# Issuing all table clears of a graph layer from SyncE, in six parts with loads between them

## What was changed

SyncE issues all 72 grains: 26 of the first table, then the loads that stood there before, then up to grain 42 in all (the last 10 of the first table and 6 of the second), and the rest of the second in parts of 6, 8, 10 and 6, each after the loads of one of the steps 4 to 7. ScalarE issues none, and its wait for the first table goes. No waits are added for the grains.

```diff
-LATER_CLEARS = (0, 0, 0, 14, 12, 10, 0, 0)
-LOADS_AT = 26
+CLEARS_TO = (26, 42, 48, 56, 66, 72)
...
             sp.wait_ge(consts, 1)
-            for i in range(GRAINS):
-                if i == LOADS_AT:
-                    load_x(AHEAD + 4, 0, True)
-                    load_edges(2, 0, True)
-                    load_x(AHEAD + 5, 1, True)
-                sp.dma_start(grain(0, i), zero).then_inc(table_zeroed[0], 16)
+            def clears(part):
+
+                for i in range(CLEARS_TO[part - 1] if part else 0, CLEARS_TO[part]):
+                    t, i = divmod(i, GRAINS)
+                    sp.dma_start(grain(t, i), zero).then_inc(table_zeroed[t], 16)
+
+            clears(0)
+            load_x(AHEAD + 4, 0, True)
+            load_edges(2, 0, True)
+            load_x(AHEAD + 5, 1, True)
+            clears(1)
...
-            with sp.Fori(1, PARK) as k:
+            for i in range(4):
+                step(1, i)
+                clears(i + 2)
+            with sp.Fori(2, PARK) as k:
                 for i in range(4):
                     step(k, i)
...
-            def clear(s):
-
-                if LATER_CLEARS[s] and not sum(LATER_CLEARS[:s]):
-                    act.wait_ge(table_zeroed[0], 16 * GRAINS)
-                    nc.scalar.nop(nofuse=True)
-                for j in range(LATER_CLEARS[s]):
-                    act.dma_start(grain(1, sum(LATER_CLEARS[:s]) + j), zero).then_inc(table_zeroed[1], 16)
-
...
             for s in range(8):
-                clear(s)
                 step(s // 4, s % 4, first=(s < 4))
```

More of the change, by code:

```diff
@@ L56, in build_kernel @@
     assert 4 * PARK + AHEAD - 2 == IN_Z and NC - AHEAD - 4 * XEND == 2
-    assert GRAINS == sum(LATER_CLEARS) and AHEAD % 4 == 0 and XEND + 2 == LOOPS
+    assert 2 * GRAINS == CLEARS_TO[-1] and AHEAD % 4 == 0 and XEND + 2 == LOOPS
     assert AHEAD <= IN_Z // 2 and (IN_Z // 2 + AHEAD) * COLS <= IN_Z * COLS - GRAIN * ROW
```

## The computation

```python
h = relu(layernorm(x))
sums   = segment_sum(edge_attr, src, 100000)        # 50000 x 64 -> 100000 x 64
counts = segment_sum(ones, src, 100000)
v_e = sums / maximum(counts, 1)
comb = concatenate([h, v_e, global_attr[0] for every node], axis=1)
out = batchnorm(relu(comb @ W1 + b1), g1, bt1)
out = batchnorm(relu(out  @ W2 + b2), g2, bt2)
out = batchnorm(relu(out  @ W3 + b3), g3, bt3)
return x + out
```

## Where the time went without the edit

| | before |
|---|---|
| median of 3 runs | 1366.6 us (1363.48 to 1367.62) |
| profiled execution | 1364.53 us, span 1362.2 us |
| PE / DVE / ACT / POOL busy | 942.3 / 925.8 / 732.8 / 722.7 us |
| largest share of the chain that ended last | POOL `edge_sums` L535, 24% |
| ScalarE's clears in that chain (ACTq L1006) | 3% |
| SyncE's clears in that chain (SPq L378) | 3% |
| DMA | 248.48 MB, 182 GB/s over the span |

### Profiler output for the unedited kernel

The page is one execution under the profiler, slowest core; times in us unless marked ns, Lnnn a source line. Parts: engine busy times, 40 slices in busy tenths (PEclk is TensorE's granted clock), DMA queues, the critical chain, the costliest instruction groups (busy, mean ns, idle before and its releaser), DMA issues.

```text
span 1362.2 us, 22287 instructions
## 1 busy us (share of the span) xinstructions
PE 942.3 (69%) x5190; PEld 655.8 (48%) x5190; DVE 925.8 (68%) x3460; ACT 732.8 (54%) x1672; POOL 722.7 (53%) x494
## 2 busy tenths in 40 slices
PE   2404487786777888787888866177777687775674
PEld 1303365565656666566666645055555421215553
DVE  4603478787778778787877753077887589895554
ACT  7403477676776777677677732022222267677800
POOL 5011278888888888888888888744445300000000
PEclk9855657767777666767666675589999889896666
DMA  8999956556556665566677653399788600006999
GB/s 319 406 352 396 350 93 125 103 95 114 108 103 99 114 111 95 109 135 134 138 149 145 116 98 18 43 369 337 260 273 273 206 33 0 1 1 245 419 419 391
DMA packets 138214, 248.48 MB, mean 182 GB/s; under 512 B 72572, under 2 KB 73532, under 8 KB 138172
## 3 DMA queue, kind: packets, MB, share of 16 engines
q1 hardware_dynamic: 75644, 208.37, 43.2%
q0 software_dynamic: 57344, 13.22, 16.9%
q10 hardware_dynamic: 5184, 26.36, 4.8%
HBM read 149.28 MB, written 98.61 MB: 182 GB/s over the span
## 4 chain that ended last, share of the span: by engine, by line
DMA 28%; POOL 25%; issue 15%; PE 12%; DVE 9%; SPq 6%; ACTq 3%; ACT 2%; DVEq 0%; POOLq 0%
POOL edge_sums L535 24%; DMA edge_sums<-Z 13%; DMA Z<-edge_sums 7%; PE ps L1262 7%; DMA Z<-in_x_dram 7%; SPq L378 3%; ACTq L1006 3%; DVE ps L845 2%; DVE work L829 2%; DVE Z L829 1%; DVE Z L600 1%; PE ps L1223 1%; PE ps L1144 1%; PE ps L1145 1%; ACT Z L965 1%
## 5 line engine op out<-in xcount | busy, mean ns | idle before, releaser
L535 POOL DMA_INDIRECT edge_sums<-Z x392 | 611.2, 1559 | 249.8 <-issue 112.0
L600 DVE TENSOR_SCALAR_CACHE_REDUCE Z<-Z 128x512 bf16<-128x512 int32 (+3 forms) x392 | 307.0, 783 | 0.0
L1127 PE MATMUL ps<-Z 128*128 128x512 bf16 (+3 forms) x392 | 117.5, 423 | 208.7 <-ACT Z L952 172.7
L980 ACT ACTIVATE Z<-work,small 128x64 f32<-128x64 f32 x718 | 248.5, 440 | 0.3 <-DVE small L739 0.3
L1144 PE MATMUL ps<-Z 128*128 128x66 f32 x784 | 217.9, 374 | 13.9 <-ACT Z L959 13.5
L1145 PE MATMUL ps<-Z 66*128 66x66 f32 x784 | 213.3, 368 | 0.0
L1144 PEld LDWEIGHTS ps<-Z 128*128 128x128 f32 x784 | 178.4, 280 | 28.9 <-ACT Z L959 19.2
L845 DVE BATCH_NORM_STATS2 ps<-Z (+2 forms) x294 | 181.1, 679 | 7.6 <-ACT Z L1094 7.3
L1127 PEld LDWEIGHTS ps<-Z 128*128 128x128 bf16 x392 | 47.2, 122 | 280.1 <-issue 228.0
L1145 PEld LDWEIGHTS ps<-Z 66*128 66x128 f32 x784 | 179.7, 282 | 0.0
L965 ACT COPY Z<-ps 128x264 f32<-128x264 f32 x98 | 37.3, 380 | 212.7 <-DMA edge_sums<-Z 196.4
(11 more groups left out here) (111 smaller groups left out, 1334.5 us busy)
## 6 DMA issues: line engine op xcount, KB each, us to landing
Z<-edge_sums SPq DMA_DIRECT2D x69, 520.0 KB, 5.0
edge_sums<-Z SPq DMA_DIRECT2D x36, 715.0 KB, 19.6
edge_sums<-Z ACTq DMA_DIRECT2D x36, 715.0 KB, 14.2
Z<-in_src_dram SPq DMA_DIRECT2D x48, 512.0 KB
Z<-in_x_dram SPq DMA_DIRECT2D x46, 512.0 KB, 10.1
out_dram<-Z SPq DMA_DIRECT2D x46, 512.0 KB, 9.6
work<-in_x_dram SPq DMA_DIRECT2D x89, 256.0 KB, 3.0
work<-edge_sums SPq DMA_DIRECT2D x26, 520.0 KB, 4.2
```

The lines of the kernel that those rows point to most:

```text
L535: nc.gpsimd.indirect_dma_start(out=tables[t], out_offset=bass.IndirectOffsetOnAxis(ap=target[b][:, j:j + 1], axis=0), in_=rows[b][:, j * L ...
L600: nc.vector.tensor_scalar(sel[h][:, t, t * P:H * P].rearrange("q (i p) -> q i p", p=P), cols[:, j:H * (h + 1), :], srcf[b][:, j:j + 1], 0. ...
L980: ins = nc.scalar.activation(h_tile[b][0:n, g * D:(g + 1) * D], tile[0:n, g * D:(g + 1) * D], ACT.Relu, bias=small[0:n, NSHIFT + b, g:g + ...
L1127: nc.tensor.matmul(ps[:, h, q], high_mid[b][:, j, :], sel[h][:, t, q], start=(t == 0), stop=(t == H - 1))
```

## Measured

Run time went down by 0.68%.

The kernel takes 1357.23 us (median of 8 runs, 1354.59 to 1360.88) against 1366.21 us before (8 runs, 1363.48 to 1370.22), 0.9932 of it, with a 95% interval of 0.9916 to 0.9948: about 9 us faster. The profiled execution took 1355.77 us, its span is 1354.0 us.

A forecast was written before the change was run, and what follows sets the result against it. The prediction took the clears' write stream and GpSimd's adds as limits in turn, GpSimd from group 2 on. Group 2 starting at about 165 instead of 179.3 saves 14 us, some perhaps lost to landings: 1353 us, range 1346 to 1364.

The forecast's parts named there:

- group 2's start sets the end: From group 2 on GpSimd is the limit, 1.85 us per scatter-add, so its start, 165 instead of 179.3, goes straight through.
- ScalarE's clears held VectorE and group 1: GpSimd's 32.57 us wait ahead of 147.02 hangs on ScalarE's clears; after, group 1's targets ready near 110 to 115.
- The adds of the four half-groups: Groups 0 and 1 on GpSimd follow by issue and landing: 91.8 to 107.3, then about 126, 145 and 165.
- the landing: Time after each half-group's 7.3 us issue on GpSimd, some 12 us, read from the gap ahead of 166.30.
- the clears end near 163: Write stream: same bytes, DMA engines busy 0.72 even at 160 to 170, so the second table is cleared near 163.
- SyncE's backlog bridges the gap in issue at the first table's end: SyncE keeps a backlog of some 20 us; the idle gap in issue while loads wait should fit in it.
- The feared outcome: Loads behind clears arrive late, SyncE stalls with sixteen clears unissued, second table cleared at 186: about 1373 us.

## Looking back

### Why the prediction was right in time and sign, and where it missed

**The main cause.** Before, ScalarE first waited for the first table to be cleared, until 90.97 us, and then issued the second table's 36 clears in front of its steps 3, 4 and 5. Step 5's first cast, which VectorE needs before it writes the targets of group 1 (the last group whose adds go to the first table alone), came only at 144.96. Group 1's adds therefore started at 147.02 us and their second half landed at 178.2 us, some 10 us after the second table was cleared. After the change the targets are there at 84 us, group 1 starts at 122.51, and group 2 waits only for the last clear: it starts at 169.19 instead of 179.30. The run that shows it: with ScalarE still issuing all clears of the second table, in one block placed just behind that cast, the kernel took 1355.22 us (0.9907 of before); with the same block just ahead of the cast it took 1363.93 us (0.9988).

**That group 2's start sets the end** was right in the main. The last add moved from 878.60 to 870.94, and the span from 1362.2 to 1354.0. Of the 10.1 us by which group 2 starts earlier, 2.4 were lost on the way, most of it in two waits of GpSimd, 1.40 us at 350.97 and 0.94 us at 770.03, where before it had one of 0.41 us (0.30 is usual between adds). What started these two waits was not traced.

**That ScalarE's clears held VectorE and group 1** was right, but the release of group 1's targets was put too late, "near 110 to 115": it came at 84.24, so group 1 starts when group 0's second half has landed and waits for nothing else.

**The adds of the four half-groups** (the two halves of groups 0 and 1, one after the other) were forecast from the issue of four adds and a landing each: group 1's halves at 126 and 145 us, and group 2 at 165. Group 1's halves came at 122.51 and 136.86, and with GpSimd's wait for the second table taken from ahead of group 2's first half, this half came at 152.28. The term that failed is the landing, taken as 12 us from one gap of the trace before; it measured 7.26 to 8.62 us in these places. The gap of 12 us was not typical: there ScalarE's clears and SyncE's loads ran beside the adds, in two queues. With the loads of step 6 held back until the clears were done, and nothing else changed in the kernel before, the same idle was 8.08 instead of 12.07 us; in every run it was 7.17 to 8.91 us where the clears were under way in one engine's queue and the other engine's was not busy. With group 1 held to 146.26 us in the changed kernel the same loads were issued, but behind the clears in the one queue, and the idle was 8.27 us. Whether the second queue as such costs the 4 us, or the loads that run beside the adds in it, no run separates. The Trainium skill, "DMA: Bandwidth & Descriptors", section "Queues, rings and completion order", says that each DMA engine takes turns between the queues that it has work for; the trace agrees with it, 8.08 against 12.07 us, but does not show that this is the cause.

**That the clears end near 163** was wrong in size by 5 us, and wrong in rank: the forecast had the half-groups end last, at 165, and it is the clears, at 168. Its premise held, that SyncE's backlog bridges the gap in issue at the first table's end: the DMA share was 1.02 from 88 to 90 us, against 0.19 before. But the loads between the clears take their turn in the same queue: the last clear was issued at 147.67 and took 20.36 us to land, and with the loads of steps 4 to 7 put behind all clears it landed at 159.5. With GpSimd's wait for the second table moved behind four more adds, the kernel took 1349.68 us: the clears are what holds it.

**That the forecast came so close was partly luck.** Group 2 starts at the later of two times. The forecast took the later one from the adds, some 13 us too late, and it fell near the end of the clears, which had been put 5 us too early. So group 2 was forecast at 165 and came at 169.19, and 1353 us is only 4.2 us below the 1357.23 measured.

**The feared outcome**, that SyncE stalls on its loads with sixteen clears unissued and the second table is cleared at 186 us, didn't come: the view of SyncE's waits shows none from 80 to 150 us. Late loads can cost the whole gain in another way. With all 46 later clears in one block ahead of these loads the kernel took 1366.49 us, as slow as before, though the clears were done at 159.5: group 3's edges were issued from 141 us on, and group 2 waited for its targets until 176.09.

**What SyncE's taking over brings by itself** is shorter landings, not a table that is cleared sooner: the last clear lands at 168 us in both kernels. With group 1 held to 146.26 us in the changed kernel, nearly as late as before, group 2 still started at 171.40 instead of 179.30 and the total was 1360.85 us (0.9958 of before), more than half of the gain. In the kernel before, with the loads of step 6 held back, a landing that was 4 us shorter took off 2.4 us (1363.84 us). An early group 1, with the clears left to ScalarE, gives all of it (1355.22 us). The two don't add up: in both kernels with an early group 1 the clears hold group 2.

### What to carry to other kernels

When an engine issues a block of transfers, look for the one instruction behind the block that another engine waits for, in the program's order of both engines; moving the block past that one cast was worth as much as moving it to another engine. When a chain of waits is shortened, work out every other thing that its end waits for: here the gain ended where the clears began to be last. A landing time read from one gap need not hold for other traffic (12.07 us here against 7.17 to 8.91); take it from a gap with the traffic that the changed kernel will have.

### What the runs showed of the hardware

Issuing a large transfer isn't cheap for the engine that issues it behind a backlog of others. SyncE's first nine clears of 715 KB took 0.45 to 0.66 us each to issue, though the DMA share was already 0.89 (13 to 18 us, before). Behind a full stream (DMA share 1.05 to 1.07 from 100 to 139 us) ScalarE spent 52.51 us on 36 issues, 1.46 us each, when it issued the second table's clears in one block, and SyncE 82.05 us on 46, 1.78 us each, when its later clears stood in one block: nearly the pace at which the bytes go out (715 KB at about 400 GB/s are 1.8 us). In the changed kernel the last clear issued by SyncE landed 20.36 us later. The Trainium skill, "DMA: Bandwidth & Descriptors", section "Issuing engines are not separate DMA queues", says that transfers of several engines share the same 16 DMA engines and that issuing from several saves only sequencer time, which is usually small beside the transfer. The first agrees with these traces, in which the last clear lands at 168 us with one or with two engines issuing; the second is otherwise here, since the sequencer time was nearly as long as the transfers and held back ScalarE's work behind it.

Four indirect adds landed later beside two busy queues than beside one: 12.07 and 12.02 us of idle with both SyncE's loads and ScalarE's clears running, 7.17 to 8.91 us where one engine's queue alone was busy.
